# A recommendation tower on one core: gathers per step, the place of layer 1, and one load in place of four

## What was changed

GpSimd issues eight gathers in each step after its first one, where it issued nine in the steps of pairs 7 to 10. Layer 1 stood whole in front of the third group up to step 7 and, from step 8, in three parts in front of the first three groups. Now it stands whole in front of the third group in step 4, in two parts in front of the second and the third group in steps 5 to 11, and in three parts from step 12. The four loads of `x4`, 32 partitions each, become one load of 128 partitions whose source is read four times.

```diff
-GATHERS = {DVE_PAIRS: TPC + 4} | {t: TPC + 1 for t in range(2 * PPT - 1, 3 * PPT - 1)}
+L1_EARLY = [{2: range(L1_TILES)}, {1: range(2), 2: range(2, L1_TILES)}]
+GATHERS = {DVE_PAIRS: TPC + 4}
...
-                eng.wait_ge(x4_loaded[t % 2], 16 * 4 * (t // 2 + t % 2))
+                eng.wait_ge(x4_loaded[t % 2], 16 * (t // 2 + t % 2))
...
-                for q in range(4):
-                    sp.dma_start(x4[QUAD * q:QUAD * (q + 1), t % 2, :], wheel[t // PPT % 2, t % PPT, 0:FIELDS, :])\
-                        .then_inc(x4_loaded[t % 2], 16)
+                src = wheel[t // PPT % 2, t % PPT, 0:FIELDS, :]
+                src = bass.AP(src.tensor, src.offset, [[0, P128 // FIELDS], [COLS, FIELDS], [1, COLS]])
+                sp.dma_start(x4[:, t % 2, :], src).then_inc(x4_loaded[t % 2], 16)
...
-                    if p < 2 * PPT:
-
-                        if g == 2:
-                            layer1(p - 2, j % 2)
+                    if p < 3 * PPT:
+
+                        if g in L1_EARLY[p > PPT] and in_range(p - 2):
+                            layer1(p - 2, j % 2, L1_EARLY[p > PPT][g])
                     elif g < GROUPS - 1 and in_range(p - 2):
                         layer1(p - 2, j % 2, range(2 * g, min(2 * g + 2, L1_TILES)))
```

## The program it belongs to

```python
e = stack([tbl_f[ids[:, f]] for f in range(32)], axis=1)      # 1024 x 32 x 16
x0 = xk = e
for W in (W0, W1, W2):                                        # 32 x h x 64
    xk = relu(einsum('bmd,bhd,mhk->bkd', x0, xk, W))
    outs.append(sum(xk, axis=2))
h = concatenate([concatenate(outs, axis=1), dense_ctx], axis=1)  # 1024 x 208
h = maximum(h @ W_top1 + b_top1, 0)                           # 512
h = maximum(h @ W_top2 + b_top2, 0)                           # 256
y = h @ W_top3
```

## Baseline

| | |
|---|---|
| time, median of 3 | 635.12 us |
| the profiled execution | 636.76 us, span 635.0 us |
| PE busy | 600.5 us (95%) |
| DVE (VectorE) busy | 590.7 us (93%) |
| POOL (GpSimd) busy | 438.8 us (69%) |
| ACT (ScalarE) busy | 333.6 us (53%) |
| granted clock of TensorE, mean | 0.992 |

### Its profile

How to read it: one execution, slowest core, us unless ns; L and a number is a source line. 1 busy time by engine, 2 the same in 40 slices (tenths; PEclk the granted TensorE clock), 3 DMA queues, 4 the chain that set the end, 5 groups by cost and what they waited for, 6 DMA issues and landing times.

```text
span 635.0 us, 8821 instructions
## 1 busy us (share of the span) xinstructions
PE 600.5 (95%) x3210; PEld 256.8 (40%) x3210; DVE 590.7 (93%) x293; ACT 333.6 (53%) x597; POOL 438.8 (69%) x351
## 2 busy tenths in 40 slices
PE   6869988999999899999999999999999999998988
PEld 6745433433333333333333333333333333333355
DVE  5669999999999999999999999999999999999774
ACT  0316545665545456665555556666555555666242
POOL 7777878888888888888888888886883355320020
PEclk9979999999999999999999999999999999999999
DMA  8588494449433745448433745357442733300000
GB/s 296 132 293 305 90 324 141 136 92 292 133 113 92 222 152 155 136 98 285 129 118 93 238 137 154 136 130 258 147 125 71 262 102 136 132 2 1 1 2 1
DMA packets 49198, 93.06 MB, mean 147 GB/s; under 512 B 12881, under 2 KB 35873, under 8 KB 40834
## 3 DMA queue, kind: packets, MB, share of 16 engines
q1 hardware_dynamic: 39554, 89.60, 42.3%
q0 software_dynamic: 7584, 1.96, 3.6%
q10 hardware_dynamic: 2016, 0.93, 0.6%
HBM read 82.75 MB, written 9.70 MB: 146 GB/s over the span
## 4 chain that ended last, share of the span: by engine, by line
PE 63%; POOL 20%; issue 7%; DMA 3%; DVE 3%; SPq 2%; ACT 1%; ACTq 0%; POOLq 0%; DVEq 0%
PE acc_l L834 47%; POOL rows L426 9%; PE acc_l L819 8%; POOL z L481 6%; DVE z L706 3%; PE turned L792 2%; PE turned L796 2%; POOL zacc L441 2%; POOL rows L463 2%; DMA wheel<-lines 2%; SPq L308 1%; PE acc_l L845 1%; DMA rows<-tbl,ids_sb 1%; PE turned L856 1%; DMA x<-wheel 1%
## 5 line engine op out<-in xcount | busy, mean ns | idle before, releaser
L706 DVE TENSOR_TENSOR z<-xb,xk 128x2048 f32<-128x2048 f32 x256 | 565.1, 2281 | 25.7 <-PE acc_l L834 12.7
L834 PE MATMUL acc_l<-z,w_sb 128*64 128x512 f32 x1920 | 436.4, 596 | 9.9 <-DVE z L706 8.8
L426 POOL DMA_INDIRECT rows<-tbl,ids_sb x224 | 216.3, 966 | 68.4 <-issue 66.3
L834 PEld LDWEIGHTS acc_l<-z,w_sb 128*64 128x64 f32 x1920 | 140.7, 137 | 246.0 <-issue 242.1
L481 POOL TENSOR_TENSOR z<-x,xb 128x2048 f32<-128x2048 f32 x29 | 132.6, 4571 | 45.4 <-DMA xb<-wheel 45.0
L546 ACT ACTIVATE xk<-r 32x512 f32<-32x512 f32 x256 | 151.6, 592 | 20.3 <-DVE z L706 16.6
L528 ACT ACTIVATE r<-acc_l 64x256 f32<-64x256 f32 x72 | 27.3, 379 | 184.8 <-PE acc_l L819 178.8
L819 PE MATMUL acc_l<-z,w_sb 128*64 128x256 f32 (+1 forms) x640 | 86.4, 384 | 5.9 <-POOL z L481 3.9
L542 ACT ACTIVATE xk<-r 64x512 f32<-64x512 f32 x128 | 76.3, 596 | 5.9 <-DVE z L706 3.4
L819 PEld LDWEIGHTS acc_l<-z,w_sb 128*64 128x64 f32 (+1 forms) x640 | 44.5, 135 | 71.3 <-issue 60.1
L441 POOL TENSOR_TENSOR zacc<-zacc,r 128x512 f32<-128x512 f32 (+1 forms) x31 | 39.7, 1280 | 43.6 <-ACT r L532 35.1
(11 more groups left out here) (66 smaller groups left out, 139.4 us busy)
## 6 DMA issues: line engine op xcount, KB each, us to landing
xb<-wheel SPq DMA_DIRECT2D x64, 1024.0 KB, 5.4
x<-wheel SPq DMA_DIRECT2D x124, 64.0 KB, 5.7
rows<-tbl,ids_sb POOLq DMA_INDIRECT x237
wheel<-lines SPq DMA_DIRECT2D x12, 160.0 KB
wheel<-lines SPq DMA_DIRECT2D x7, 256.0 KB
wheel<-lines SPq DMA_DIRECT2D x7, 192.0 KB
wheel<-lines SPq DMA_DIRECT2D x6, 224.0 KB
xb<-pack SPq DMA_DIRECT2D x1, 1152.0 KB, 10.2
```

Source lines behind the costliest of these rows:

```text
L426: pool.indirect_dma_start(out=rows[:, tile % 2, n, :], out_offset=None, in_=tables[n], in_offset=bass.IndirectOffsetOnAxis(ap=ids_sb[:, n: ...
L706: nc.vector.tensor_tensor(z[:, n, g % 2, :, :], xb[:, s, v0:v0 + GROUP, :], xk[n][:, u, :].unsqueeze(1).broadcast_to([P128, GROUP, COLS]), ...
L834: last = nc.tensor.matmul(acc[bank][HID * n:HID * (n + 1), :], weights[n][:, k, :], z[:, n, g % 2, v, :], start=k == 0, stop=k == 2 * MT - 1)
```

## A guess before measuring

The prediction took a chain through GpSimd's work, with TensorE's matmuls carrying it later, to bound the kernel. Gains of 1.5 us (xb load), 0.7 us (start-up) and 1.9 us (later gaps) sum to 4.1 us, hence 631.0 us, range 628.2 to 634.4 us.

## Measured

Slower: a run takes 1.3% more time than it did.

The changed kernel takes 643.21 us (median of 4 runs, 642.32 to 644.47); the kernel before takes 635.03 us beside it. The ratio is 1.0126, with a 95% interval from 1.0100 to 1.0152. The forecast was 631.0 us.

What follows compares the result with a forecast made beforehand.

Steps and rivals of the forecast that it cites:

- The step that failed: At the load of xb for GpSimd's product: three issues fewer stand ahead of it, so the chain gains 1.5 us.
- The start-up: In the start-up, another x4 load lies on the chain; its change was estimated to gain 0.7 us.
- The chain through GpSimd: From 84.89 us, GpSimd's work to tile 2's last gather, its landing, the sort, turn and gap at 136.21 us form one chain.
- the danger: Layer 1's half before the second group meets an unready product, and tile 3's turn waits for gathers: some 2 us together, 637 us.
- the slower side: The whole kernel comes out slower than before the change; chance 0.06.
- The later gaps: VectorE's gaps of 0.23, 1.24 and 0.41 us end, as four gathers fewer save GpSimd 5.0 us by the 11th step: 1.9 us.

## Review

### Why the prediction was wrong

**The main cause of the measured outcome.** The single load of `x4` has a source whose slowest dimension is 4 (four repeats of 32 rows), and `x4` and `xb` come in more slowly with it than with the four loads it replaces. Put into the kernel before alone, this load raised the time from 635.53 to 642.82 us, a ratio of 1.0127, where the whole change measured 1.0126. With the load made from 128 different rows in one dimension, and all else as in the changed kernel, it took 632.93 us, and 632.68 us with the same rows written as four adjacent stretches of 32. With one row skipped between the four stretches, again without any repeat, it took 643.09 us. (These variants leave out the right content of `x4`, with the same bytes to the same places.) So neither the size of the transfer nor the rereading is the cause, but the form of the source.

**What the form does.** While `x4` and `xb` are on their way (54 to 60 us) the DMA rate was 297 GB/s at a busy share of 1.03, where it was 369 GB/s before, and 372 GB/s with the dimension of 128. The small packets point to how many engines take part: against four loads, the one load saves 60 packets with a slowest dimension of 4 and 48 with one of 128 (1,860 and 1,488 of those under 512 bytes, over 31 loads), 12 apart. The Trainium skill, in "DMA: Bandwidth & Descriptors" (Why a DMA increments its semaphore by 16 and not by 1), says that a transfer is split over the largest number of engines up to 16 that divides the slowest dimension of both sides, and that each of these writes one closing increment; under Rules for kernel authors it names a leading broadcast of c copies as confined to at most c engines. By that rule the four loads have 4 times 16 closing packets, the one load 4, and the one of 128 rows 16: 60 and 48 saved, and both runs agree. The profile doesn't name the engines, so "four engines" rests on these counts and that rule. The share is a mean over all 16 engines and stayed full while the rate fell; why is not shown.

**The step that failed.** The prediction took the one transfer for the four old ones with three issues of SyncE fewer, and let `xb`, and with it GpSimd's product for pair 4, come 1.5 us earlier. It put the transfer's own speed at no change without a reason: it had looked at the number of issues, and not at the order of the dimensions in the new source. The product came 7.8 us later (92.68 against 84.89 us). The saving was there: SyncE took 0.58 us from the issue of `x4` to that of `xb` instead of 1.91 us, 1.3 us less. But from that issue of `xb` to the product it took 9.15 us (83.53 to 92.68 us) instead of 5.47 us (79.42 to 84.89 us), 3.7 us more, and the rest had been lost before: 4.6 us in the start-up, by the same load, and 0.9 us at the turn of tile 1, told below. Where the form was sound the step held: with 128 different rows `xb` was issued 1.7 us earlier than in the kernel before, the product started at 83.18 us, 1.7 us earlier, and the kernel took 4.0 us less than with four loads beside the same other changes (632.93 against 636.91 us).

**The start-up.** The prediction gave it a gain of 0.7 us; it lost 4.6 us (the products of the fifth step start at 65.37 instead of 60.79 us). VectorE's product from the load for pair 1 started only 0.7 us later than before (43.06 against 42.37 us), but TensorE had by then waited 5.18 us instead of 1.15 us, and its granted clock from 48 to 54 us was 0.50, the lower level of 1.2 GHz, instead of 1.00 (2.4 GHz). The next 52 matmuls took 10.28 instead of 6.41 us, which is 3.9 of the 4.6 us. The Trainium skill, in "TensorE: Matmul & The Clock Gate" (Part 1: The HAM clock gate), lists 1.2 GHz as the state after idleness, and the trace agrees. Even with a sound load the start-up term would not have added to the 1.5 us: with 128 different rows VectorE's fifth step started 2.3 us earlier (58.51 us), but GpSimd's product of pair 3 no earlier (63.39 against 63.17 us), and pair 4's 1.7 us earlier in all.

**The chain through GpSimd held.** The prediction said that GpSimd's work from pair 4's product on sets when the ninth step starts. From the one to the other it took 51.3 us before, 52.7 us after, 51.6 us with the load alone, 52.2 us with four loads beside the other changes, and 51.3 us with 128 different rows. So in all five traces a delay of this product came through to the ninth step, wherever the gap then shows. The changed kernel loses 7.8 us up to this product, 1.4 us between it and the ninth step, and wins 1.5 us back behind: 7.7 us, the difference of the two spans. The 1.4 us lie at the turn of tile 2: ScalarE started to sort its rows at 138.82 us and to copy its turned lines 2.90 us later, instead of 1.38 us later in the kernel before, as TensorE did a part of layer 1 first.

**The place of layer 1.** The prediction named the danger that its first half meets an unfinished product, put it at part of 2 us, and gave the slower side a chance of 0.06. With four loads it happened all the same: TensorE waited 2.81 us, the next 16 matmuls of the second group took 1.5 us longer than 3.65 us (the granted clock was 0.72 from 90 to 96 us), and VectorE stood for 4.07 us in the middle of a step in which it had not stood before. The half also stands in front of the turn of tile 1, the tile that pair 4 belongs to: from the fifth step's first product to the copy of the turned lines it was 9.77 us instead of 8.91 us, 0.86 us more, about what the first two tiles of layer 1 take there (1.0 us). The two other parts of the change, with four loads, gave 1.0024 (1.0006 to 1.0042) of the time before. With the slow load they added nothing to its loss (1.0126 and 1.0127), so the parts do not add up. The fewer gathers and the new place were not run apart, so what each is worth alone stays open.

**The later gaps.** The 1.9 us forecast for the end of VectorE's gaps of 0.23, 1.24 and 0.41 us behind the ninth step were about right: from the start of that step to the end of the span it took 498.8 us before and 497.3 us after, 1.5 us less. With the load alone, gaps of 1.17 and 0.36 us were still there, and with four loads beside the other changes they were gone, so the fewer gathers or the place of layer 1, or both, ended them.

### What to carry to other kernels

When transfers are merged, look first at the slowest dimension of both sides: a broadcast of four copies written outermost kept the bytes and saved three issues, and cost 1.3% of the kernel. Compare the page's packet count and the rate at a full DMA share before and after; here both had changed in the first trace, and pointed to the load before any experiment. Work that is moved to an earlier place in a tuned order needs its input earlier too, so check when that input is ready against the new place, and count the matmuls behind a long wait at half the clock.

### What was not expected of the hardware

- A source of 4 times 32 adjacent rows behaved as one dimension of 128 (632.68 us, 47,709 packets); one skipped row between the stretches made it slow (643.09 us, 47,338 packets).
- A transfer that reads one row 128 times in one dimension of 128 took the kernel to 636.83 us, 3.9 us more than with 128 different rows. For some 1.4 us around 51.6 us its rate was down to between 75 and 140 GB/s. Why is open.
